# Sampling with four images per loop body, and two of a tap's four units summed on GpSimd

## The diff under test

The loop body holds four images on all engines but SyncE, which keeps two. GpSimd sums the units 1 and 3 of a tap, VectorE the units 0 and 2, and GpSimd's product buffers go from two to four. TensorE's `spread` for tap 1 is issued with the last two units of the pass before. The diff, cut:

```diff
+BODY = 4
...
-            step(dve.tensor_scalar(turns[:], ps_n[0:1, 1:2], 0.5, None, ALU.mult))
+            dve.tensor_scalar(turns[:, 1:2], ps_n[0:1, 1:2], 0.5, None, ALU.mult)
+            step(dve.tensor_scalar(turns[:, 0:1], ps_n[0:1, 1:2], 1.0 / BODY, None, ALU.mult))
...
-    DONE = (QUARTERS - 1) * K2
+    DONE = QUARTERS // 2 * K2
...
-        prod_p = [sb(f"prod_p{i}", [P, 4, SPAN]) for i in range(2)]
+        prod_p = [sb(f"prod_p{i}", [P, 4, SPAN]) for i in range(4)]
...
         def passes(eng, one):
-            n = eng.value_load(turns[0:1, 0:1], min_val=NIMG // 2, max_val=MAXPASS // 2)
+            n = eng.value_load(turns[0:1, 0:1], min_val=NIMG // BODY, max_val=MAXPASS // BODY)
             with eng.Fori(0, n) as j:
-                for par in range(2):
-                    one(2 * j + par, j, par)
-            return n
+                for i in range(BODY):
+                    one(BODY * j + i, BODY // 2 * j + i // 2, i % 2)
+            return BODY // 2 * n
...
         # gpsimd
-                    wait_apart(pool, s_prod, UNITS * q + QUARTERS * k + QUARTERS + FREE[s_prod], s_carrier)
...
-                    of = prod_p[(K2 * par + k) % 2][:]
+                    for i in range(2):
+                        j, V = 2 * i + 1, DONE * q + 2 * k + i
+                        wait_apart(pool, s_prod, UNITS * q + QUARTERS * k + j + 1 + FREE[s_prod], s_carrier)
...
+                        of = prod_p[(DONE * par + 2 * k + i) % 4][:]
...
         # vector: weigh
-                if j < QUARTERS - 1:
+                if j % 2 == 0:
...
-                    dve.wait_ge(s_val_p, K2 * q + k - 1 + FREE[s_val_p])
-                    to = prod_p[(K2 * par + k) % 2]
+                    dve.wait_ge(s_val_p, V - 3 + FREE[s_val_p])
+                    to = prod_p[(DONE * par + 2 * k + j // 2) % 4]
...
         # vector: add_rows
-                if j == QUARTERS - 1:
+                if j % 2:
                     return
...
         # tensor: turn
-                wait_apart(pe, s_val, DONE * q + (QUARTERS - 1) * k + 2 + h + FREE[s_val], s_carrier)
-                if h == 1:
-                    wait_apart(pe, s_val_p, K2 * q + k + 1 + FREE[s_val_p], s_carrier)
+                wait_apart(pe, s_val, DONE * q + 2 * k + h + 1 + FREE[s_val], s_carrier)
+                wait_apart(pe, s_val_p, DONE * q + 2 * k + h + 1 + FREE[s_val_p], s_carrier)
...
         # tensor: one
-                    if quarter < 2:
+                    if quarter < 2 and k > 0:
...
                 for u in range(2):
                     taps(u, UNITS * (q + 1) + u, q + 1, K2 * (q + 1), K2 * (1 - par) % 2, 1 - par)
+                    spread(1, K2 * (q + 1) + 1, j + par, 1 - par, u)
```

More of the change, by code:

```diff
@@ L59 @@
 MAXPASS = NIMG * SHIFTS
+BODY = 4
+assert NIMG % BODY == 0 and (SHIFTS - 1) % BODY == 0
 def conv_weights_phase(nc, tag, consts, wq, wk, wv, wo, w_om, w_dcn, keep, spent):
@@ L745, in sampling_phase @@
         s_carrier = sem("carrier")
-        BEFORE = {s_taps: 1, s_prod: 2, s_val: 3, s_val_p: 2, s_v_ps: 1, s_valT: 1, s_fin: 1, s_fin_ps: 1}
-        FREE = {s_taps: 1, s_prod: 2, s_val: 3, s_val_p: 2, s_v_ps: 3, s_valT: 3, s_out: 2, s_fin: 1, s_fin_ps: 1}
+        BEFORE = {s_taps: 1, s_prod: 2, s_val: 3, s_val_p: 4, s_v_ps: 1, s_valT: 1, s_fin: 1, s_fin_ps: 1}
+        FREE = {s_taps: 1, s_prod: 2, s_val: 3, s_val_p: 4, s_v_ps: 3, s_valT: 3, s_out: 2, s_fin: 1, s_fin_ps: 1}
         N_PARTS = 3
@@ L803, in _ @@
             load(1, 1, 0)
-            n = sp.value_load(turns[0:1, 0:1], min_val=NIMG // 2, max_val=MAXPASS // 2)
+            n = sp.value_load(turns[0:1, 1:2], min_val=NIMG // 2, max_val=MAXPASS // 2)
             with sp.Fori(1, n) as j:
@@ L829, in one @@
                         masked(pool, q + 1, 1 - par)
-                    wait_apart(pool, s_prod, UNITS * q + QUARTERS * k + QUARTERS + FREE[s_prod], s_carrier)
-                    if k % 2 == 0:
-                        wait_apart(pool, s_v_ps, 2 * (TAPS2 * q + t - 1) + FREE[s_v_ps], s_carrier)
-                    of = prod_p[(K2 * par + k) % 2][:]
-                    each = of.rearrange("p a (s y) -> p (a s) y", y=WIN)
-                    pool.tensor_tensor(two[:], each[:, :, 0:2], each[:, :, 2:4], ALU.add).then_inc(s_two, 1)
@@ L836, in one @@
[L836 to L842, removed]
+                    for i in range(2):
+                        j, V = 2 * i + 1, DONE * q + 2 * k + i
+                        wait_apart(pool, s_prod, UNITS * q + QUARTERS * k + j + 1 + FREE[s_prod], s_carrier)
+                        if k % 2 == 0 and i == 0:
+                            wait_apart(pool, s_v_ps, 2 * (TAPS2 * q + t - 1) + FREE[s_v_ps], s_carrier)
+                        of = prod_p[(DONE * par + 2 * k + i) % 4][:]
+                        each = of.rearrange("p a (s y) -> p (a s) y", y=WIN)
+                        pool.tensor_tensor(two[:], each[:, :, 0:2], each[:, :, 2:4], ALU.add).then_inc(s_two, 1)
+                        wait_apart(pool, s_two, V + 1, s_carrier)
+                        pool.tensor_tensor(four[:], two[:, :, 0], two[:, :, 1], ALU.add).then_inc(s_four, 1)
+                        wait_apart(pool, s_four, V + 1, s_carrier)
+                        pool.tensor_tensor(places(k, j, (TAPS2 * par + t) % 2),
+                                           four[:].rearrange("p (r b s) -> p r b s", r=2, b=2),
+                                           of.rearrange("p (r b) (s y) -> p r b s y", r=2, y=WIN)[:, :, :, :, WIN - 1],
+                                           ALU.add).then_inc(s_val_p, 1)
@@ L925, in weigh @@
                 k, j = u // QUARTERS, u % QUARTERS
-                U, V = UNITS * q + u, DONE * q + (QUARTERS - 1) * k + j
+                U, V = UNITS * q + u, DONE * q + 2 * k + j // 2
                 dve.wait_ge(s_taps, U + 1 + FREE[s_taps])
-                if j < QUARTERS - 1:
+                if j % 2 == 0:
                     dve.wait_ge(s_val, V - 1 + FREE[s_val])
@@ L941, in V_par @@
             def V_par(par, k, j):
-                return (DONE * par + (QUARTERS - 1) * k + j) % 2
+                return (DONE * par + 2 * k + j // 2) % 2
             def add_rows(u, q, par):
@@ L1092, in one @@
                     taps(u, UNITS * (q + 1) + u, q + 1, K2 * (q + 1), K2 * (1 - par) % 2, 1 - par)
+                    spread(1, K2 * (q + 1) + 1, j + par, 1 - par, u)
             def last_turn(q, par, h):
-                wait_apart(pe, s_val, DONE * (q - 1) + (QUARTERS - 1) * (K2 - 1) + 2 + h + FREE[s_val], s_carrier)
-                if h == 1:
-                    wait_apart(pe, s_val_p, K2 * q + FREE[s_val_p], s_carrier)
+                wait_apart(pe, s_val, DONE * q - 1 + h + FREE[s_val], s_carrier)
+                wait_apart(pe, s_val_p, DONE * q - 1 + h + FREE[s_val_p], s_carrier)
                 wait_apart(pe, s_valT, 2 * (TAPS2 * q - 1) + h + FREE[s_valT], s_carrier)
@@ L1109, in _ @@
                 taps(u, u, 0, 0, 0, 0)
+                spread(1, 1, 0, 0, u)
             n = passes(pe, one)
@@ L2681, in conv_attention_hybrid @@
             drop, same, last_before = (tile(conv, name, [P, MAXPASS + 1]) for name in ("drop", "same", "last_before"))
-            turns = tile(conv, "turns", [1, 1], I32)
+            turns = tile(conv, "turns", [1, 2], I32)
             dy, mask = (tile(conv, name, [P, NIMG, K2, NBLK // 2, 2, 2, GRP // 2]) for name in ("dy", "mask"))
```

## The program it belongs to

```python
py = hh - PAD + ki + dy          # one offset per group (4), tap (9) and place
px = ww - PAD + kj + dx
y0, x0 = jnp.floor(py), jnp.floor(px)
...
v = gather(y0i, x0i) * ((1 - wy) * (1 - wx)) + gather(y0i, x0i + 1) * ((1 - wy) * wx) \
  + gather(y0i + 1, x0i) * (wy * (1 - wx)) + gather(y0i + 1, x0i + 1) * (wy * wx)
v = v * m
return jnp.einsum('ogck,bgckhw->bohw', wr, v)
```

## Where the time went without the edit

| | |
|---|---|
| median of 3 runs | 4109.31 us (4098.9 to 4110.9) |
| profiled execution, its own time | 4108.69 us |
| its span in the profile | 4106.9 us |
| granted TensorE clock, mean of the span | 0.871 |
| sampling, first and last tap matmul (L1029) | 379.4 to 1331.0 us |

### Profiler output for the unedited kernel

The page is one execution under the profiler, slowest core; times in us unless marked ns, Lnnn a source line. Parts: engine busy times, 40 slices in busy tenths (PEclk is TensorE's granted clock), DMA queues, the critical chain, the costliest instruction groups (busy, mean ns, idle before and its releaser), DMA issues. The chain is left out here.

```text
span 4106.9 us, 87809 instructions
## 1 busy us (share of the span) xinstructions
PE 3096.4 (75%) x30921; PEld 1464.4 (36%) x30921; DVE 2469.7 (60%) x4081; ACT 1616.3 (39%) x2419; POOL 1649.6 (40%) x1644
## 2 busy tenths in 40 slices
PE   5994888888888599994330999999965889954585
PEld 3452444444444233434220222222211333343353
DVE  3775888888888465656331444444435888854364
ACT  1223666666666255440000444444422444411232
POOL 0001333333333266665776111111126766047674
PEclk9996999999999699995555999999986999955797
DMA  1113000000000000001101111111111101010114
GB/s 38 49 41 124 13 13 8 13 13 8 13 10 8 2 1 0 1 1 35 39 29 39 31 36 37 34 38 35 36 29 20 20 17 19 2 24 18 30 40 101
DMA packets 216451, 109.04 MB, mean 27 GB/s; under 512 B 188874, under 2 KB 192239, under 8 KB 216152
## 3 DMA queue, kind: packets, MB, share of 16 engines
q1 hardware_dynamic: 187624, 70.81, 7.2%
q0 software_dynamic: 28528, 34.01, 2.9%
HBM read 56.75 MB, written 51.02 MB: 26 GB/s over the span
## 5 line engine op out<-in xcount | busy, mean ns | idle before, releaser
L2237 DVE TENSOR_TENSOR l2e_h<-l2e_act,l2e_ps 114x512 f32<-114x512 f32 x432 | 296.8, 687 | 513.7 <-ACT l2e_act L2211 513.7
L1029 PE MATMUL dcn_ps_t<-dcn_win,dcn_hat_x 64*32 64x160 f32 x18496 | 512.9, 330 | 65.0 <-DVE dcn_prod L937 38.8
L2262 PE MATMUL l2e_ps<-l2e_xT,l2e_wi 64*114 64x512 f32 x1728 | 465.3, 630 | 0.7 <-ACT l2e_xT L2199 0.7
L937 DVE TENSOR_TENSOR dcn_prod<-dcn_ps_t,dcn_hat_y 128x640 f32<-128x640 f32 x434 | 349.6, 820 | 160.5 <-PE dcn_ps_t L1029 157.5
L2211 ACT ACTIVATE l2e_act<-l2e_ps 114x512 f32<-114x512 f32 x432 | 257.9, 597 | 374.9 <-PE l2e_ps L2262 374.9
L1029 PEld LDWEIGHTS dcn_ps_t<-dcn_win,dcn_hat_x 64*32 64x32 f32 x18496 | 308.0, 109 | 262.5 <-issue 255.5
L952 DVE TENSOR_REDUCE dcn_val<-dcn_prod 128x128 f32<-128x640 f32 x433 | 349.9, 808 | 0.0
L835 POOL TENSOR_TENSOR dcn_two<-dcn_prod_p 128x256 f32<-128x256 f32 x144 | 93.2, 647 | 584.3 <-DVE dcn_prod_p L937 584.3
L1273 POOL DMA_INDIRECT l3a_got<-l_y_table,l3a_idx x256 | 278.2, 1087 | 104.4 <-issue 76.1
L1840 POOL DMA_INDIRECT l_x_table<-l2d_put_x,l2d_idx x256 | 260.7, 1018 | 81.6 <-issue 77.1
L2188 POOL COPY l2e_wi<-l_w_in 128x684 f32 x72 | 54.6, 759 | 567.9 <-PE l2e_ps L2262 560.3
(11 more groups left out here) (434 smaller groups left out, 5837.8 us busy)
## 6 DMA issues: line engine op xcount, KB each, us to landing
l2e_x<-l_x_table SPq DMA_DIRECT2D x144, 128.0 KB, 2.3
l_y_table<-l2e_y SPq DMA_DIRECT2D x72, 128.0 KB, 1.9
l_x_table<-dcn_zeros POOLq DMA_DIRECT2D x12, 512.0 KB, 9.4
l3e_x<-l_x_table SPq DMA_DIRECT2D x40, 132.0 KB, 2.3
dcn_rows<-rows_by_column SPq DMA_DIRECT2D x17, 256.0 KB, 2.7
front_xin<-in_x_dram SPq DMA_DIRECT2D x8, 512.0 KB, 4.1
rows_by_column<-front_yT SPq DMA_DIRECT2D x32, 128.0 KB, 2.1
l_y_by_token<-dcn_zeros POOLq DMA_DIRECT2D x8, 512.0 KB, 19.1
```

The source lines that it names most:

```text
L937: dve.tensor_tensor(to[:].rearrange("p a (g c y) -> p a g c y", g=2, c=CG), got.rearrange("p a (g c y) -> p a g c y", g=2, c=CG), hats.uns ...
L1029: last = pe.matmul(ps_t[u % 2][t * W:(t + 1) * W, r, b * ROOM:b * ROOM + SPAN], hat_x[pk][own, at * W:(at + 1) * W], win[par][own, :, :, a ...
L2237: dve.tensor_tensor(h[at][0:chunk, :], act1[c % 2][0:chunk, :], ps_3[c % 2][0:chunk, :], ALU.mult).then_inc(s_h, 1)
L2262: last = pe.matmul(ps[c % 2][0:chunk, :], wi[par][half, c * chunk:(c + 1) * chunk], xT[par][half, :], start=True, stop=True)
```

## Forecast, written ahead of the run

It took sampling to be bound by VectorE and TensorE taking turns, with TensorE waiting for VectorE's products. From 4109 us it took 40 us of wait and 26 us of jumps, giving 4043 us, between 3995 and 4085.

## On the chip

The kernel now needs 1.8% less time.

| | before | after |
|---|---|---|
| median | 4106.58 us | 4033.48 us (4030.88 to 4033.82, 4 runs) |
| ratio | | 0.9821, interval 0.9807 to 0.9836 |
| profiled execution, its span | 4106.9 us | 4029.1 us |
| mean granted clock | 0.871 | 0.874 |
| sampling, first to last `add_taps` | 394.3 to 1336.5 us | 393.4 to 1257.4 us |

The 17 executions of `add_taps` mark the passes, one in each and one at the end. Their first and last stand 942.1 us apart before and 864.0 us after. That is 78.1 us less, and the spans differ by 77.8 us: all of it lies in sampling.

What follows compares the result with a forecast made beforehand.

Steps and rivals of the forecast that it cites:

- three quarters of TensorE's wait comes back, 40 us: Sampling stage: of TensorE's 55 us idle before tap matmuls, mostly waiting for VectorE's products, three quarters, 40 us, come back.
- comes once per image and stays: Sampling: TensorE's wait for the finished rows before L1063, 46.8 us in 14 passes, is not shortened.
- TensorE's work stays: Sampling: TensorE's own work is unchanged, so only part of its wait can come back.
- four fewer jumps, 6.4 us each, 26 us: Sampling loop: the longer body halves the jumps back; four fewer at 6.4 us each give 26 us.
- GpSimd with twice the sums did not set the pace: Sampling: GpSimd, with 144 more sums, needs 47 us per pass, below a pass of 53 us or more.
- A sum was put at about 2.3 us with its hand-offs: GpSimd in sampling: each sum takes about 2.3 us with hand-offs, 18 of them per pass.
- The rival that a longer body pays for code at every image, ending near 4140 us: Sampling loop: eight stalls more, +51 us, GpSimd's tightness eating most of the 40 us; about 4140 us; chance of slower 0.05.
- VectorE stopped being the limit, as said: Sampling: VectorE's need falls from 1.43 to 1.22 us per unit, below TensorE's.

Runs made afterwards that it cites:

- longer body alone: The kernel before with the loop body of four images, three units still on VectorE, one on GpSimd and `spread` where it was: 4090.32 us against 4105.61 us, ratio 0.996.

## Looking back

### Why the prediction was right

The forecast was 4043 us, 66 us less; measured were 4033.48 us, 73 us less. The direction and the main cause were right. Of the two terms, one was 23 us too small and the other some 13 us too large; that the sum came within 10 us owes something to luck, as these two errors partly cancel.

**The main cause is VectorE's load per tap.** GpSimd took one 0.81 us reduction of three per tap from VectorE. Before, VectorE needed 1.43 us per unit and made TensorE wait for its products and for the finished rows; an ordinary pass (one without a jump of the loop in it) of 36 units lasted 57.16 us, after the change 52.97 us. Two units of a tap summed on each engine, without the longer loop body and the early `spread`, took the kernel from 4105.61 to 4038.08 us, 67.5 us of the roughly 73. With the changed kernel left as it is and the reduction given back to VectorE as a sum that nobody reads, it took 4082.85 us and passes of 56.46 us. That returns 49.4 us, and 3.5 of the 4.2 us per pass; the longer body without the split had passes of 56.80 us. So it was the load on VectorE, and not the buffers or the earlier hand-off of GpSimd's values, that made most of the time.

**The step "three quarters of TensorE's wait comes back, 40 us" was too small.** It took the wait before the tap matmuls (55 us over the stage) as all that VectorE cost. Ordinary passes gave 62.9 us. What one of them lost shows in TensorE's own time. It starts the same 1234 matmuls in each. Means over the ordinary passes, with the gaps of the missing `spread` records counted as work:

| kernel | pass | TensorE's work | its idle time | granted clock |
|---|---|---|---|---|
| before | 57.16 us | 48.5 us | 8.6 us | 0.955 |
| after | 52.97 us | 46.4 us | 6.5 us | 0.984 |
| after, reduction given back to VectorE | 56.46 us | 47.8 us | 8.7 us | 0.962 |

So half of the 4.2 us per pass is less idle time, and half is the same work done faster, at a higher granted clock. Giving the reduction back undid all of the first and most of the second. In three parts:

- TensorE's wait for products fell by 1.4 us per pass (3.1 to 1.7), 23 us in 16 passes. That is less than half of the wait, where three quarters were assumed.
- TensorE's wait for the finished rows, which the prediction said "comes once per image and stays", fell from 56.0 to 42.8 us over the 17 times it occurs, 0.8 us each. The reduction of unit 5, which stood on VectorE just before the accumulation that starts this chain, is one of those taken away; ScalarE's wait for the accumulation fell from 42.2 to 26.9 us. With the reduction given back the wait was 54.6 us.
- TensorE's work fell by 2.1 us per pass, a term that the prediction put at nothing ("TensorE's work stays"). Its tap matmuls, busy time over count, went from 427.6 / 15424 = 27.7 ns to 425.4 / 15889 = 26.8 ns; with the reduction given back they took 408.5 / 14976 = 27.3 ns.

These are 4.3 us, against 4.2 us measured. One place where the clock fell is right behind the wait for the finished rows. The four transposes there took 0.63 us at the full clock and up to 1.09 us below it. Before the change they were slow in 12 of 17 images, behind waits of mostly 3.4 us; after it in 4 of 17, behind waits of 2.5 us; with the reduction given back in 9 of 17, behind waits of 3.2 to 3.4 us. All of these transposes and the wait before them, before the change and after it (number, then duration in ns: least, median, most; of the last line, total us and number of waits):

```profile
L1063 PE MATMUL dcn_ps_v<-k_ident,dcn_fin x68: 272/417/448, 396.5 to 1339.3; 128*128 128x128 f32 x68
...
  ACT dcn_fin L888: 56.0, 17
```

```profile
L1067 PE MATMUL dcn_ps_v<-k_ident,dcn_fin x68: 272/273/447, 395.5 to 1260.2; 128*128 128x128 f32 x68
...
  ACT dcn_fin L893: 42.8, 17
```

**The step "four fewer jumps, 6.4 us each, 26 us" was too large.** Two errors lie in it. The 6.4 us came from counting the instructions missing in three slices of 5 us around the stall against a slice with 126. But the 1234 matmuls of an ordinary pass make 108 in 5 us on average; by that measure 3 x 108 - 216 = 108 are missing, worth 5.0 us. The passes with a jump before the change were in fact 4.62 us longer than the others. And the jumps that stay cost more: 6.62 us after the change. So jumps gave 12.5 us inside sampling. As run times, the longer body gave 15.3 us by itself and 6.2 us once the split was in place. A pass with a jump had 3.4 us more idle time and 1.2 us more work on TensorE before the change, and 3.8 us and 2.8 us more after it. So most of the dearer jump is work at the lower clock: in each of the three jumps after the change the first two units of 32 tap matmuls took 1.2 to 1.3 us instead of 0.85 us; in the seven before it the second took at most 1.07 us. Why the clock stays low for longer there is not settled. The length of the body does not decide it alone: the one jump with eight images in the body cost 5.0 us.

**The steps that held.** GpSimd with twice the sums did not set the pace: VectorE waited 1.2 us for it in 750 us. A sum was put at about 2.3 us with its hand-offs and took 1.9 us (0.64 + 0.40 + 0.52 us and two hand-offs of 0.18 us), so GpSimd's need was overstated, on the safe side. The rival that a longer body pays for code at every image, ending near 4140 us, did not occur: ordinary passes took 53.04 us with eight images in the body, 52.97 us with four and 52.97 us with two. VectorE stopped being the limit, as said: cutting a further 6.0 us per pass from it, with half of each reduction left out, shortened a pass by only 0.37 us. TensorE was then at work for 46.6 of 52.6 us.

**Two rules that bear on this.** All engines thin out together at a jump, and in the 30 jumps of all runs TensorE stood idle for 3.1 to 5.3 us with no wait that the profile shows. By the Trainium skill, Runtime: NRT & Kernel Launch, "Instruction fetch mechanics", prefetch of instructions is purely sequential and a taken branch to a page not at hand waits for a fetch. The traces agree in that ordinary passes grow no longer in a body of up to eight images and only those with a jump do; they do not prove the fetch, as the instruction queues moved 6 packets in 15 us around the jump before the change and 5 in 16 us of ordinary work after it. VectorE's operations kept their durations when GpSimd's busy time over 750 us rose from 256 us (longer body alone) to 464 us: the reduction took 809 ns in both, the weighing 817 to 823 ns. By the Trainium skill, SBUF — State Buffer, "SBUF: two separate sides", VectorE and GpSimd block each other where VectorE's operation runs in a two-port performance mode, or has two inputs in SBUF while GpSimd's operation reads SBUF. The weighing has one input in PSUM and the reduction only one input, and by their unchanged durations the trace agrees.

### What to carry to other kernels

When two engines alternate through two buffers, moving work off the one that needs more per unit pays until the other one's floor is reached, and then nearly stops: the first 7.3 us taken off gave 4.2 us per pass, the next 6.0 us gave 0.37 us. Count not only the direct wait for the product, but also the in-order chains that the removed instruction stood in front of, and the clock that an engine gets when it idles less: here that was half of what an ordinary pass gained. Price a loop jump by the length of passes with and without one, not by the work missing in the slices around it.

### What the runs showed of the hardware

A loop jump of this program cost 4.2 to 7.0 us per turn, as a mean of each run. In the 30 jumps of the eight runs TensorE stood idle for 3.1 to 5.3 us; the longest, 4.6 to 5.3 us, came with four images in the body and the `spread` for tap 1 at the start of a pass, in two kernels. Behind one of them the granted clock was 0.50 for a slice of 5 us, and a unit of 32 tap matmuls took 1.32 us instead of 0.85 us. Stalls of nearly the same length (3.1 to 4.0 us) were followed by none, one or two slow units.

Before the change the four transposes behind TensorE's wait for the finished rows took 0.99 to 1.09 us in 12 of 17 images and 0.63 us in 5; waits of 3.4 us stood ahead of slow ones and of fast ones. After it, with waits of 2.5 us, 13 of 17 took 0.63 us.
